# Attention and experts on one core: cosine exponentials without a bias, rope halves on VectorE, first batch's output products in the last iteration

### What is the reference?

```
xn  = layernorm(x)
cos = softmax(g * unit(xn Wq') . unit(xn Wk')) (xn Wv')          16 heads of 8 columns, no mask
x1  = xn + causal_attention(rmsnorm(xn), rotary, 16 heads, 4 key heads) wo
f   = rmsnorm(x1) * g2
w   = softmax(f gate), the two greatest of 4, made to sum to 1
ffn = x1 + sum over e of w[e] * (silu(f w1[e]) * (f w3[e])) w2[e]     4 experts, hidden 384
out = x + cos + ffn
```

### What was edited?

- **Cosine exponentials without a bias.** `cos_shift` is split into a rounded half and the rest, and put into a column `rest_of_q`, which stands in two rows of the queries against rows of ones in the keys. So each head gets its own 64-row block: `k_cos_t` has a second plane, `choose` has four parts in place of three, and the row copies of iteration 0 are four on each engine, with the column as their bias. Score step 3 waits for all of VectorE's copies, in place of the first maxima at step 4.
- **Start.** The second rope halves move from GpSimd to VectorE. Six unread products run ahead of the products of chunks 1 to 3, and six rather than four before the scores.
- **Value units.** The third diagonal unit of each causal half is taken at the step of the fourth.
- **Last iteration.** The first batch's attention is transposed at steps 3 and 4, and its output products are made at steps 28 and 32, as side jobs; VectorE adds, squares and sums.
- **Tail by batch.** The first batch's features are scaled and transposed behind the last unit, and its experts start at once. The second batch's output products, sums and scaling, and both gates, are put between expert products of chunks 0 and 1; ScalarE changes its tables between them (8 loads in all from the last exponential on).

```diff
-EARLY_WARM_UP, WARM_UP = 28, 4
+EARLY_WARM_UP, BETWEEN_CHUNKS, WARM_UP = 28, 6, 6
...
+    for n, (kind, half, j) in enumerate(UNITS * iters):
+        if kind == CAUSAL and j == half * CT + 2:
+            at[n] = at[n + 1]
...
+    if not more:
+        out += [(3, 0, ("att", it, 0)), (4, 0, ("att", it, 1)), (28, 0, ("wo", it, 0)), (32, 0, ("wo", it, 1))]
...
-                if ALL_STEPS[n % STEPS][0] == COS:
-                    act.activation(step_probs(n), step_scores(n), ACT.Exp, bias=cos_shift[:, :])\
-                       .then_inc(probs_ready, 1)
-                else:
-                    act.activation(step_probs(n), step_scores(n), ACT.Exp).then_inc(probs_ready, 1)
+                act.activation(step_probs(n), step_scores(n), ACT.Exp).then_inc(probs_ready, 1)
...
+            copy_xf(0)
+            copy_xf(1)
+            copy_attention(2)
+            copy_attention(3)
+            load_table(2, ACT.Silu)
             for c in range(CHUNKS):
                 for k in range(EXPERTS * HT):
+                    if c < BATCH and k == 3:
+                        load_table(3 + 2 * c, ACT.Exp)
+                        exponentials_of_logits(c)
+                        load_table(4 + 2 * c, ACT.Silu)
+                    if c == 0 and k == 9:
+                        load_table(7, ACT.Sqrt)
+                        root_mean_squares(1)
+                        load_table(8, ACT.Silu)
...
+                    if c == 1 and k == 0:
+                        copy_xf(2)
+                        copy_xf(3)
+                    if c < BATCH and k == 1:
+                        copy_logits(c)
...
                 write_second_cos_halves(c - 1)
+                write_second_rope_halves(c - 1)
                 normalise_units(c)
...
-            for i in range(3):
-                dve.wait_ge(first_rows_in_psum, 4 + i)
-                dve.tensor_copy(first_rows(i, 1), ps[:, 5 + i, :]).then_inc(other_rows_copied, 1)
+            write_second_rope_halves(CHUNKS - 1)
+            dve.wait_ge(choices_made, 14)
+            for i in range(4):
+                dve.wait_ge(first_rows_in_psum, 5 + i)
+                dve.tensor_scalar(first_rows(i, 1), ps[:, 4 + i, :], (rest_of_q, rest_of_k)[i // 2][:, :], None, ALU.add)\
+                   .then_inc(other_rows_copied, 1)
...
+                if n == END:
+                    invert_rms(0)
+                    normalise_f(0)
...
+            def second_batch_part(k):
+                if k == 1:
+                    add_attention(2)
+                    add_attention(3)
+                elif k in (6, 7):
+                    dve.wait_ge(ffn_in_done["residual"], k - 5)
+                    if k == 6:
+                        dve.wait_ge(gating_done["transposed"], 2)
+                    sum_squares(k - 4)
+                    if k == 7:
+                        mean_squares(1)
+                elif k == 9:
+                    invert_rms(1)
+                    normalise_f(2)
+                elif k == 10:
+                    normalise_f(3)
...
+                if c:
+                    warm_up(BETWEEN_CHUNKS, 6 + c % 2)
                 pe.wait_ge(rope_input_ready, c)
...
-                if n == FIRST_MAX_STEPS[0]:
-
-                    pe.wait_ge(other_rows_copied, 3)
+                if n == 3:
+
+                    pe.wait_ge(other_rows_copied, 4)
...
+            transpose_f(0)
+            pe.wait_ge(sums_copied, 4 * ITERS)
+            transpose_attention(2)
...
+            transpose_attention(3)
+            transpose_f(1)
+            pe.wait_ge(expert_weights_landed, 48)
+            pe.wait_ge(gating_done["copied"], 1)
+            up(0, 0)
+            pe.wait_ge(gating_done["copied"], 2)
             for c in range(CHUNKS):
+                if c == 1:
+                    pe.wait_ge(gating_done["weight_steps"], 2)
+                    transpose_f(2)
+                    transpose_f(3)
                 for k in range(1, EXPERTS * HT):
                     up(c, k)
+                    if c == 0 and k == 1:
+                        project_out(2)
+                        project_out(3)
+                    if c < BATCH and k == 2:
+                        gate(2 * c)
+                        gate(2 * c + 1)
+                    if c < BATCH and k == 3:
+                        if c == 0:
+                            pe.wait_ge(ffn_in_done["residual"], 2)
+                        transpose_logits(c)
```

More of the change, by code:

```diff
@@ L567, in pad_cos_values @@
                 ins.then_inc(v_cos_padded, 1)
-            rotate(0)
-            for c in range(1, CHUNKS):
+            for c in range(CHUNKS):
                 rotate(c)
-                write_second_rope_halves(c - 1)
             pool.wait_ge(v_copied, 2)
@@ L723, in _ @@
-            square(CHUNKS - 1)
-            act.wait_ge(gating_done["mean_squares"], 1)
-            act.activation(sum_sq[:, :], sum_sq[:, :], ACT.Sqrt).then_inc(gating_done["rms"], 1)
-            for c in range(CHUNKS):
-                act.wait_ge(gating_done["transposed"], c + 1)
-                act.activation(xf_t[:, c * CHUNK:(c + 1) * CHUNK], ps[:, 4 + c % 2, :], ACT.Copy,
-                               scale=g2_col[:, :]).then_inc(gating_done["copied"], 1)
-            load_table(2, ACT.Exp)
@@ new lines, in copy_logits, with exponentials_of_logits @@
+            def copy_logits(b):
+                act.wait_ge(gating_done["products"], 2 * b + 2)
+                act.activation(logits_of_batch[b], ps[:, 7, :], ACT.Copy).then_inc(gating_done["logits_copied"], 1)
+            def exponentials_of_logits(b):
+                tiles = slice(b * SEQ_TILES, (b + 1) * SEQ_TILES)
+                act.wait_ge(gating_done["weight_steps"], b * WEIGHT_STEPS + 2)
+                act.activation(g_exp[:, tiles, :], logits[:, tiles, :], ACT.Exp).then_inc(gating_done["logit_exps"], 1)
@@ L949, in _ @@
             dve.wait_ge(buffers_cleared, 9)
             for n in range(END + 1):
+                if n == END:
+                    invert_rms(0)
+                    normalise_f(0)
                 for job in JOBS_AT.get((n, 0), []):
                     empty_banks(job)
-                if n in UNITS_AT and UNITS_AT[n] % UNITS_AN_ITERATION in LAST_OF_HALF:
-                    copy_sums(UNITS_AT[n])
+                for unit in UNITS_AT.get(n, []):
+                    if unit % UNITS_AN_ITERATION in LAST_OF_HALF:
+                        copy_sums(unit)
@@ L1073, in _, with warm_up @@
             pe.wait_ge(constants_made, 4)
+            def warm_up(products, wait_bank):
+                for _ in range(products):
+                    pe.matmul(ps[:, wait_bank, 0:P], ident[:, :], ident[:, :], start=True, stop=True)
             def transpose_xn(c):
@@ L1095, in project_chunk @@
                 ins.then_inc(projected, 1)
-            def warm_up(products, wait_bank):
-                for _ in range(products):
-                    pe.matmul(ps[:, wait_bank, 0:P], ident[:, :], ident[:, :], start=True, stop=True)
             def fill_banks(n):
@@ L1238, in _ @@
                     fill_banks(job)
-                if n in UNITS_AT:
-                    value_unit(UNITS_AT[n])
+                for unit in UNITS_AT.get(n, []):
+                    value_unit(unit)
                 for job in JOBS_AT.get((n, 1), []):
@@ L1282, in gate @@
             def gate(c):
[L1283 removed]
+                pe.wait_ge(gating_done["copied"], c // 2 * 2 + 2)
                 pe.matmul(ps[32 * c:32 * c + 32, 7, :], w_gate[:, :], xf_t[:, c * CHUNK:(c + 1) * CHUNK],
@@ L1295, in down @@
                 ins.then_inc(experts_done["down_products"], 1)
-            pe.wait_ge(ffn_in_done["residual"], CHUNKS)
-            for c in range(CHUNKS):
-                pe.wait_ge(gating_done["normalised"], c + 1)
-                if c >= 2:
-                    pe.wait_ge(gating_done["copied"], c - 1)
-                for t in range(CT):
-                    ins = pe.transpose(ps[:, 4 + c % 2, t * P:(t + 1) * P], f_stage[c % 2][:, t * DIM:(t + 1) * DIM],
-                                       ident[:, :])
-                ins.then_inc(gating_done["transposed"], 1)
-                if c:
-                    gate(c - 1)
```

330 lines of the change are left out of this document (190 added, 140 removed).

### Where does the old version spend its time?

How to read it: one execution, slowest core, us unless ns; L and a number is a source line. 1 busy time by engine, 2 the same in 40 slices (tenths; PEclk the granted TensorE clock), 3 DMA queues, 4 the chain that set the end, 5 groups by cost and what they waited for, 6 DMA issues and landing times.

```text
span 689.7 us, 11207 instructions
## 1 busy us (share of the span) xinstructions
PE 631.6 (92%) x4138; PEld 284.3 (41%) x4138; DVE 361.7 (52%) x1037; ACT 479.7 (70%) x521; POOL 110.5 (16%) x257
## 2 busy tenths in 40 slices
PE   7758889999999999999999999999998789999996
PEld 6433333333333333333333333333333445566654
DVE  6586875565555555556455554553611434343333
ACT  1457868898898898889889889888997332222221
POOL 4488002102100200210210031021011200000000
PEclk8886999999999999999999999999999899999999
DMA  3002113214022120316302122030000000000000
GB/s 86 1 7 41 26 26 59 31 17 64 2 46 36 29 47 7 59 23 162 56 10 47 25 39 47 3 62 1 1 3 1 0 1 0 17 1 15 1 15 16
DMA packets 17525, 19.50 MB, mean 28 GB/s; under 512 B 6720, under 2 KB 14144, under 8 KB 17472
## 3 DMA queue, kind: packets, MB, share of 16 engines
q1 hardware_dynamic: 15072, 18.50, 15.2%
q10 hardware_dynamic: 2400, 0.30, 0.3%
HBM read 3.84 MB, written 1.05 MB: 7 GB/s over the span
## 4 chain that ended last, share of the span: by engine, by line
PE 74%; DVE 11%; ACT 8%; POOL 2%; issue 2%; DMA 1%; SPq 0%; DVEq 0%; ACTq 0%; POOLq 0%
PE ps L1197 25%; PE ps L1178 18%; PE ps L1292 6%; ACT probs L698 6%; PE ps L1278 6%; PE ps L1279 5%; PE ps L1123 5%; PE ps L1147 3%; DVE neg_piece L836 2%; DVE masked_scores L832 2%; DVE out_t L915 2%; PE ps L1140 1%; PE ps L1136 1%; DMA x_tok<-in_x 1%; PE ps L1089 1%
## 5 line engine op out<-in xcount | busy, mean ns | idle before, releaser
L698 ACT ACTIVATE probs<-ps,cos_shift 128x1024 f32<-128x1024 f32 x256 | 269.8, 1113 | 29.6 <-PE ps L1178 27.5
L701 ACT ACTIVATE probs<-ps 128x1024 f32<-128x1024 f32 (+2 forms) x160 | 144.7, 940 | 29.0 <-PE ps L1178 27.6
L832 DVE CUSTOM_DVE_ANT_0 masked_scores<-ps,mask_q 128x384 bf16<-128x384 f32 (+3 forms) x256 | 111.7, 488 | 73.7 <-PE ps L1123 73.0
L1197 PE MATMUL ps<-probs,v_cos_pad 128*32 128x512 f32 x1024 | 137.7, 610 | 0.0
L1178 PE MATMUL ps<-q_cos_t,k_cos_t 64*128 64x512 f32 x512 | 123.8, 482 | 5.0 <-ACT probs L698 3.9
L592 POOL TENSOR_SCALAR_AFFINE_SELECT probs<-probs 128x512 f32<-128x512 f32 x64 | 40.3, 635 | 404.2 <-ACT probs L701 404.2
L1178 PEld LDWEIGHTS ps<-q_cos_t,k_cos_t 64*128 64x128 f32 x512 | 48.2, 186 | 127.6 <-ACT probs L698 91.2
L739 ACT ACTIVATE probs<-ps 128x512 f32<-128x512 f32 x48 | 28.5, 597 | 96.3 <-PE ps L1279 84.9
L836 DVE TENSOR_REDUCE neg_piece<-ps 128x1 f32<-128x512 f32 x128 | 82.2, 684 | 22.8 <-PE ps L1123 22.8
L1197 PE MATMUL ps<-probs,v_causal_pad 128*32 128x512 f32 (+3 forms) x768 | 81.6, 498 | 0.3 <-POOL probs L592 0.3
L1123 PE MATMUL ps<-k_causal_t,q_causal_t 33*128 33x512 f32 (+3 forms) x384 | 64.4, 373 | 16.2 <-DVE neg_piece L836 9.0
(11 more groups left out here) (142 smaller groups left out, 458.1 us busy)
## 6 DMA issues: line engine op xcount, KB each, us to landing
q_causal_t<-parts_t_rope SPq DMA_DIRECT2D x64, 64.0 KB
q_cos_t<-parts_t_cos SPq DMA_DIRECT2D x56, 64.0 KB
k_cos_t<-parts_t_cos SPq DMA_DIRECT2D x28, 64.0 KB
k_cos_t<-parts_t_cos SPq DMA_DIRECT2D x56, 32.0 KB
parts_cos<-in_w SPq DMA_DIRECT2D x2, 768.0 KB, 5.7
x_tok<-in_x SPq DMA_DIRECT2D x4, 256.0 KB, 4.4
k_causal_t<-parts_t_rope SPq DMA_DIRECT2D x16, 64.0 KB
k_causal_t<-parts_t_rope SPq DMA_DIRECT2D x32, 32.0 KB
```

Of the source, the lines that this page charges most:

```text
L698: act.activation(step_probs(n), step_scores(n), ACT.Exp, bias=cos_shift[:, :])\
L701: act.activation(step_probs(n), step_scores(n), ACT.Exp).then_inc(probs_ready, 1)
L832: ins = dve.tensor_tensor_reduce(out=masked_scores[:, head % 2, at:at + keys], in0=scores, in1=mask_q[:, BANK - keys:BANK], scale=-1.0, sc ...
L1197: ins = pe.matmul(acc[32 * h:32 * h + 32, lo:], v, unit_probs(n)[:, h, lo:], start=j == 0, stop=True, skip_group_check=True)
```

### How long did it take before?

| | us |
|---|---|
| median of 3 runs | 691.45 (690.83 to 691.85) |
| profiled execution, its own time | 691.39 |
| its span, first to last instruction | 689.7 |
| TensorE busy | 631.6 |
| ScalarE busy | 479.7 |
| VectorE busy | 361.7 |
| GpSimd busy | 110.5 |

### Faster or slower?

Run time went down by 2.3%.

The changed kernel takes 675.29 us in the median of four runs (673.88 to 676.58), the kernel before 691.36 beside it: a ratio of 0.9766 (0.9744 to 0.9788), 16.1 us less, where 10.7 less were forecast.

What follows compares the result with a forecast made beforehand. TensorE, busy 92% of the span, was taken to set the pace. Start +1.9, exponentials -2.1, pairing 0, last iteration +1.5 and tail -12.0 made -10.7 us against 691.39: 680.7 us, eight-in-ten range 674.5 to 686.2.

Steps and rivals of the forecast that it cites:

- forecast case: The prediction's main case for the whole kernel, 677.5 to 684.5 us, given a 58% chance.
- start, B with the first exponentials: First value-weight product to first double out-transposition: later row copies delay score step 3, half-speed stretch stays; +1.9 us.
- middle: exponentials and pairing, C: Six iterations between double out-transpositions: 19 pairs of exponentials on the chain shorten, -2.1 us; pairing adds 0.
- last iteration, D: Seventh double out-transposition to last value product: four added jobs, VectorE's sums of squares delaying a copy; +1.5 us.
- tail to the third down product, E: Last value product to chunk 1's third down product: overhead falls from 26.6 to 14.6 us; -12.0 us.
- Value units paired: Third diagonal unit moved beside the fourth in the middle: 0, with 1.5 us either way.
- Rival 3: Start stays warm, with no half-speed stretch at 62 to 68 us: 677.8 us; 13% chance.
- Rival 1: Experts starve at hand-offs in chunks 0 and 1: -6.7 in place of -12.0, 686.0 us; 15% chance.
- Rival 2: Each table switch in the experts holds ScalarE for a second load's 1.28 us: +5.5, 686.2 us; 4% chance.
- Rival 4: ScalarE was the bound, so all 15.9 us of exponentials come back: 666.9 us; 5% chance.
- Rival 5: Idle TensorE at step 3 makes half speed hold on through the first iteration: 698.7 us; 3% chance.
- Rival 6: Hidden steps come out one for one as waits in the experts, overhead 26.6 again: 692.7 us; 2% chance.

Runs made afterwards that it cites:

- run 1: Kernel before with only the bias column taken off its cosine exponentials (constant shift left out): 684.65 us, ratio 0.9918.
- run 4: Changed kernel with a bias column (value zero) put back on its cosine exponentials: 677.42 us, ratio 0.9820.
- run 2: Kernel before with only the value products paired, the third diagonal unit of each causal half issued right ahead of the fourth: 687.62 us, ratio 0.9958.
- run 3: Kernel before with both the bias column off its cosine exponentials and the value products paired: 683.73 us, ratio 0.9897.
- run 6: Changed kernel without the six unread products between the projected chunks: 674.38 us, ratio 0.9765.
- run 7: Changed kernel with the first batch's two output products moved in the last iteration from steps 28 and 32 to 35 and 41: 670.49 us, ratio 0.9707.
- run 10: Changed kernel with VectorE's row copies first and all four first-batch jobs of the last iteration at steps 35, 41 and 49: 668.60 us, ratio 0.9690.
- run 11: Changed kernel with each batch's two gate products pulled apart, the first one hidden block earlier: 675.81 us, ratio 0.9808.
- run 8: Changed kernel with two more pairs of table loads, one in each of expert chunks 0 and 1: 675.14 us, ratio 0.9780.
- run 9: Changed kernel with VectorE's row copies ahead of the last second halves and the two output products at steps 35 and 41: 670.17 us, ratio 0.9699.

### Why the prediction came out as it did

The direction, the place and the sign of the terms were right; 675.29 lies in the range, at its lower end, and below the forecast case's own 677.5. It lies there because the middle gave more than twice its term, and the tail, helped by the clock, somewhat more than its own. By term, forecast and traced:

| term | forecast | traced |
|---|---|---|
| start, B with the first exponentials | +1.9 | +2.2 |
| middle: exponentials and pairing, C | -2.1 | -4.9 |
| last iteration, D | +1.5 | +1.2 |
| tail to the third down product, E | -12.0 | -13.5 |

The four make -15.0 in the two traces, against -10.7; the medians are 16.1 apart.

**Exponentials: the step that failed.** I took the 4.2 us of the earlier trace rows for all of TensorE's waiting, and so for the most that the column could give back in the whole run, and counted 19 pairs at 0.11 us. Runs 1 and 4 measure 3.7 and 4.1 us for six iterations of the eight. Two parts of the term were too small:

- The count. The view of waits leaves out the short holds, and in the iteration looked at in run 1 these are some 0.4 of the 0.6 us. The pairs on the chain are a list of where a wait shows, not of where one engine is due just behind the other.
- The price. 269.8/256 and 111.1/112 of the earlier trace rows are busy time over count, and mix exponentials that stand alone with those that overlap the one before. Back to back, their starts are 1.012 us apart with the column and 0.920 without (medians in the traces of the kernel before and of run 1): 92 ns, not 62, and 0.18 us for a pair. At that, 19 pairs would have made 3.5 us in the whole run, and the count was still short.

ScalarE's busy time fell by 14.9 us in the six iterations (310.21 to 295.31), so about a quarter of what it saved came back. My sign "iterations 0.2 to 0.3 us under 58" was wrong: 57.3, 0.8 under the 58.1 before, 0.15 of it the pairing's. With it the last value product came at 530, not at 532 to 533.5.

**Value units paired.** 0 forecast, with 1.5 either way; run 2 has 0.9 us less in C. Within the bound, not nothing.

**Start.** Step 3 came at 62.88 for 62.7, and half speed behind it as forecast. That the term came out at 2.2 for 1.9 is partly chance. The granted clock in the changed kernel behind the first scores:

```profile
62.00:64.00 2.00, 1.11 (x6) 0.49 (x10) 0.83 (x2) 0.28 (x1) 2.00 (x3) 0.50 0.00 0
68.00:70.00 2.00, 2.00 (x10) 0.20 (x8) 1.38 (x3) 0.33 (x1) 0.00 (x0) 0.50 0.00 0
```

In another execution with the same start, that with more table loads, whose first `w_v` product came 3.15 us earlier:

```profile
62.00:64.00 2.00, 1.97 (x10) 0.83 (x6) 0.35 (x1) 0.76 (x1) 1.42 (x1) 0.50 0.00 0
66.00:68.00 2.00, 2.00 (x16) 0.75 (x18) 1.39 (x3) 1.58 (x2) 0.00 (x0) 1.00 0.00 0
```

Its stretch ended at 64, the other at 71. At an equal 6.6 us of it, B is 130.94 before and 131.6 to 131.7 after; at 10 us, 131.9 to 132.1 (runs 2 and 3) and 133.16. So the edits make B 0.7 to 1.3 us longer, and the rest of the 2.2 is that one execution's clock. "Nothing gained" for the products between chunks held (run 6). Rival 3, a start without half speed, was seen once (run 1), in no trace of the changed kernel.

**Last iteration.** 1.5 forecast; run 3's 30.89 makes it 1.7, with 0.5 of the exponentials' gain in the same stretch. The size was near, the reason wrong. I had VectorE's sums of squares hold the copy that a value unit awaits. The trace has no such wait; run 7 shows that the products stood where TensorE had no gap. The transpositions at steps 3 and 4 cost next to nothing, as forecast (run 10).

**Tail.** Of the 14.6 us of overhead forecast: to the first up product 5.6 for 4.6 (4.24 without half speed); TensorE's work inside the experts 5.5 for 8.3, because two gates run at once (run 11) and sets of transposes take some 0.43 us behind up products, not 0.59; what is left, 2.1, stands against 1.7 of waits (the view of waits lists 0.6 of it). The mis-sized term is the gates: 2.0 us, 3.9 forecast. The clock moved this stage too, unforeseen: the kernel before had two stretches of half speed in it, 83.11; with one of them the same stage took 80.69 (run 2). From that to the changed kernel's 69.66, also with one, are 11.0 us, less than the 12.0 forecast; the other 2.4 of the 13.5 are clock, and luck. Every trace of the old tail had such a stretch, five of the ten with the new one had none: less idle time goes with it, but no run set the clock by itself. That the stage's gain is the tail's own shows in run 3, where the new middle stands ahead of the old tail: 83.33 us there. The four traces with the old tail have 80.7 to 83.3, the eight with the new one as it is 68.3 to 69.7.

Rival 1 would have left E 6.7 us shorter, not 13.5. Rivals 1 and 2 both fell by the rows at k = 3: the silu behind the loads comes at 548.18, 2.6 us behind its up products, and yet the next up products follow the down product without a wait. Run 8 shows that this is a matter of the place: two blocks later, where TensorE has only up products to go on with, a pair costs 1.24 us. Rival 4 would have given 15.9 us; about a third of that came (5.7 in run 1). Rivals 5 and 6 were not seen.

What stays open: what makes one execution's half-speed stretch 3 us and another's 10. Each us of it costs some 0.35 to 0.45 us in these marks (133.16 against 131.68 in B for 10 and 6.7 us; 83.11 against 80.69 in E), not the half that the prediction took; that is most of the spread between executions (run 9).

### What carries over to other kernels?

Don't take a list of waits for the bound of a gain: where two engines run in step, put one iteration of the timeline beside the busy times and look for starts that come a little late without a listed wait. Compare traces of one change by marks inside a stage, and at equal stretches of the granted clock, before giving a difference to an edit. Added work on the engine that sets the pace belongs where that engine waits: the same two products cost 1.7 us at one pair of steps and 0.8 at another. And a price for work done back to back is read from the starts of neighbours, not from busy time over count.

### What did the runs show of the hardware?

- A 128x1024 exponential without the column is shorter by 87 ns in the mean, and back to back its neighbour starts 92 ns sooner (0.920 us for 1.012); over 192 of them in six iterations 3.7 to 4.1 us came back, 20 ns each.
- Two gate products of 512 columns, to different groups of 32 rows in PSUM, take 1.05 us together, as one does.
- A 1024-column VectorE subtraction (1.45 us) and a 640-column GpSimd product (1.53 us) took 1.07 us more each in nine traces, and not in the one whose starts lay 0.05 us otherwise.
